# Running the layer change's first batch inside attention, and moving zero fills and first loads

**Profiler page.** How to read it: one execution, slowest core, us unless ns; L and a number is a source line. 1 busy time by engine, 2 the same in 40 slices (tenths; PEclk the granted TensorE clock), 3 DMA queues, 4 the chain that set the end, 5 groups by cost and what they waited for, 6 DMA issues and landing times. The chain is left out here.

```text
span 1121.7 us, 25027 instructions
## 1 busy us (share of the span) xinstructions
PE 903.5 (81%) x9405; PEld 476.4 (42%) x9406; DVE 828.7 (74%) x1738; ACT 702.4 (63%) x1431; POOL 263.4 (23%) x230
## 2 busy tenths in 40 slices
PE   3789869799999999999881788768999889859960
PEld 2455534233333333333321556543444444438750
DVE  2555239799999999999603566549999999918785
ACT  1443312688888888888770333348899999937741
POOL 3554410000000000000002445540144443004553
PEclk9899975899999999999996888868899999969985
DMA  6457586733322223430006569779355542066626
GB/s 205 157 209 235 179 227 106 180 73 84 78 63 61 60 63 72 93 68 13 12 11 208 160 238 298 247 210 224 57 124 101 103 82 50 13 191 203 205 100 224
DMA packets 133510, 148.30 MB, mean 132 GB/s; under 512 B 19293, under 2 KB 94634, under 8 KB 132752
## 3 DMA queue, kind: packets, MB, share of 16 engines
q1 hardware_dynamic: 130064, 141.71, 46.8%
q0 software_dynamic: 3328, 4.99, 1.5%
HBM read 77.83 MB, written 69.54 MB: 131 GB/s over the span
## 5 line engine op out<-in xcount | busy, mean ns | idle before, releaser
L641 ACT ACTIVATE probsB<-psB 128x512 f32<-128x512 f32 (+2 forms) x640 | 309.8, 566 | 106.7 <-PE psB L710 86.8
L620 DVE TENSOR_REDUCE mxB<-psB 128x1 f32<-128x512 f32 (+2 forms) x448 | 259.9, 642 | 18.9 <-PE psB L681 18.1
L703 PE MATMUL psB<-qB,kB 64*128 64x512 bf16 (+3 forms) x768 | 207.7, 331 | 30.1 <-ACT probsB L641 21.1
L674 PE MATMUL psB<-kB,qB 64*128 64x512 bf16 (+3 forms) x768 | 220.9, 346 | 11.0 <-DMA hide_laterB<-hide_later 10.2
L741 PE MATMUL psB<-probsB,vB 128*32 128x512 f32 (+3 forms) x1536 | 165.0, 502 | 0.5 <-ACT probsB L641 0.5
L1540 ACT ACTIVATE psD<-psD 128x896 f32<-128x896 f32 (+2 forms) x192 | 153.5, 799 | 16.6 <-PE psD L1592 15.9
L703 PEld LDWEIGHTS psB<-qB,kB 64*128 64x128 bf16 x768 | 67.3, 94 | 185.7 <-ACT probsB L641 163.8
L1473 DVE TENSOR_REDUCE sumsD<-psD 128x1 f32<-128x128 f32 (+3 forms) x256 | 113.2, 481 | 13.6 <-DMA rankR<-rank 8.4
L681 PE MATMUL psB<-hideB,chooseB 64*128 64x128 bf16 (+1 forms) x1024 | 117.8, 211 | 0.0
L1592 PE MATMUL psD<-kD,qD 64*128 64x512 bf16 (+3 forms) x384 | 103.7, 345 | 15.3 <-POOL onesD L1515 4.3
L620 DVE TENSOR_REDUCE mx2B<-psB 128x1 f32<-128x384 f32 (+2 forms) x192 | 105.3, 594 | 14.5 <-PE psB L681 12.6
(11 more groups left out here) (196 smaller groups left out, 1499.0 us busy)
## 6 DMA issues: line engine op xcount, KB each, us to landing
v<-vaugA SPq DMA_DIRECT2D x4, 2048.0 KB, 7.6
vB<-v SPq DMA_DIRECT2D x16, 512.0 KB
qB<-q SPq DMA_DIRECT2D x32, 200.0 KB
kB<-k SPq DMA_DIRECT2D x32, 200.0 KB
qD<-q SPq DMA_DIRECT2D x32, 192.0 KB
kD<-k SPq DMA_DIRECT2D x32, 192.0 KB
back<-emptyB SPq DMA_DIRECT2D x16, 256.0 KB, 4.2
o<-outB SPq DMA_DIRECT2D x128, 32.0 KB, 1.9
```

What stands on the lines that cost most here:

```text
L620: nc.vector.tensor_reduce(dst, src, AX.X, ALU.max).then_inc(max_read, 1)
L641: nc.scalar.activation(probs[:, n % DEEP, 0:w], st[n % BANKS][:, 0:w], ACT.Exp, scale=DH ** -0.5).then_inc(exp_done, 1)
L674: ins = nc.tensor.matmul(bank[:, to:to + w], q[half[r], s, hq // 2, t * P:t * P + P], k[half[r], s, hq // 2, HALF * c:HALF * c + w], start ...
L703: ins = nc.tensor.matmul(bank[:, to:to + w], k[half[r], s, hq // 2, jt * P:jt * P + P], q[half[r], s, hq // 2, i0:i0 + w], start=True, sto ...
```

**Old kernel.**

| | before |
|---|---|
| device time, median of 3 | 1119.53 us (1117.35 to 1120.46) |
| profiled execution | 1123.53 us, span 1121.7 us |
| TensorE busy | 903.5 us, 81% |
| VectorE busy | 828.7 us, 74% |
| ScalarE busy | 702.4 us, 63% |
| GpSimd busy | 263.4 us, 23% |
| granted TensorE clock, mean | 0.899 of full |

**Computes.**

```python
xn = layernorm(x)
s = attention(rope(xn @ Wq), rope(xn @ Wk), xn @ Wv, causal=True) @ Wo   # layer 0
g = silu(ffn(xn))                       # W1, gelu, W2, with low-rank terms made from 16 rows of xn
x = x + s * g
xn = layernorm(x)
s = silu(xn @ Wg) * rms(retention(xn @ Wq1, xn @ Wk1, xn @ Wv1))         # layer 1
g = silu(moe(xn))                       # 8 experts, top 2, capacity 614 rows each
x = x + s * g
```

**Modification.** The q and k tiles are now one pair for both layers. VectorE clears them in the first stage, with one memset before the first batch's products and one inside it; the 16 zero transfers are gone, and GpSimd clears the same tiles again in the layer change. The layer change's constants, buffers and first batch move into attention: the sums of batches 0 to 2 are loaded and inverted there, and in the last group TensorE does batch 0's output projection at step 2 and its transposes at step 20, with VectorE, GpSimd and ScalarE doing the rest of the chain. Batch 3's sums are inverted in the layer change while its first batch is projected. Retention requests the first three experts' weights eight banks before its end, and their rows two banks before its end. The experts' result rows use the memory of the q and k tiles.

```diff
@@ project_and_ffn
-                zeros = aug[0:ROWS - ROWS0, 0, :].rearrange("p (a f) -> p a f", a=2)
-                for t in (groups.q, groups.k):
-                    for half in range(2):
-                        for s in range(QUADS):
-                            sp.dma_start(t[ROWS * half + ROWS0:ROWS * half + ROWS, s], zeros).then_inc(groups.zeroed, 16)
                 sp.wait_ge(xn_ready, NT)
                 load(lambda a: a[1:2])
...
                 normalise(turn(None, 0))
+                groups.clear(nc.vector, groups.q)
...
                         ins.then_inc(w_ready, 1)
+                        if not last and i == 0:
+                            groups.clear(nc.vector, groups.k)
                         rope(1)
@@ attention
+                load_second(second.sources(A, 0)[0:1])
...
+                    if x == 1:
+                        for dst, src in second.consts():
+                            sp.dma_start(dst[:], A[src]).then_inc(g2["const"], 16)
+                        sp.dma_start(second.b_router[:, :], A["b_router"].broadcast_to((P, NE))).then_inc(g2["const"], 16)
+                    if x in (QUADS, 2 * QUADS, 3 * QUADS):
+                        load_dens(x // QUADS - 1)
                     store(x, 0)
                     if x + 1 < NQ:
                         sp.wait_ge(max_read, place_of[x + 1, None] + 1)
                         place(x + 1)
+                        if x == SCALED - 1:
+                            store_rden(0)
+                    else:
+                        for b in range(1, B - 1):
+                            store_rden(b)
+                        sp.wait_ge(g2["rden_stored"], 16 * (B - 1))
+                        sp.wait_ge(g2["x1_ready"], 2)
+                        load_second(second.sources(A, 1))
+                        sp.wait_ge(g2["xn_ready"], NT)
+                        for name, held in (("x1", second.x1), ("xn1", second.xn)):
+                            sp.dma_start(A[name][0].rearrange("p (t c) -> p t c", c=D), held[:, :, :]).then_inc(g2["x1_stored"], 16)
                     store(x, 1)
+                    if x == SCALED:
+                        sp.wait_ge(g2["rden_stored"], 16)
+                        load_second(second.sources(A, 0)[1:])
...
+                def output_projection():
+                    pe.wait_ge(g2["const"], 16 * 7)
+                    pe.wait_ge(max_read, len(order))
+                    for t in range(NT):
+                        if t % 4 == 0:
+                            pe.wait_ge(g2["head_ready"], t // 4 + 1)
+                        ins = nc.tensor.matmul(ps[:, t // 4, (t % 4) * P:(t % 4) * P + P], second.headT[:, t * P:t * P + P],
+                                               second.w_out[:, :], start=True, stop=True)
+                        if t % 4 == 3:
+                            ins.then_inc(g2["s_done"], 1)
+
+                def turn_rows():
+                    for t in range(NT):
+                        pe.wait_ge(g2["xn_ready"], t + 1)
+                        ins = nc.tensor.transpose(ps[:, t // 4, (t % 4) * P:(t % 4) * P + P], second.xn[:, t, :], ident[:, :])
+                        if t % 4 == 3:
+                            ins.then_inc(g2["turned"], 1)
...
                             products(*waiting.pop(0))
+                        if x == NQ - 1 and e == PROJECT_AT:
+                            output_projection()
+                        if x == NQ - 1 and e == TURN_AT:
+                            turn_rows()
@@ between_layers
-                first = turn(None, 0)
-                heads(first)
-                residual(first)
-                normalise(first)
...
-                output_projection(turn(None, 0))
-                transposes(turn(None, 0))
@@ retention
                 for n in range(BANKS + 1):
+                    if n == BANKS - 8:
+                        expert.load_ident(sp, A)
+                        for e in range(BUFS):
+                            expert.load_weights(sp, A, e)
+                    if n == BANKS - 2:
+                        sp.wait_ge(scattered, 16 * 2 * NT * B)
+                        for e in range(BUFS):
+                            expert.load_x(sp, A, e)
@@ experts_and_finish
-                sp.dma_start(ident[:, :], A["ident"]).then_inc(x_in[0], 16)
-                load_x(0)
-                load_weights(0)
                 load_retention(0)
-                for e in range(1, BUFS):
-                    load_x(e)
-                    load_weights(e)
                 load_retention(1)
```

More of the change, by code:

```diff
@@ L93 @@
 class Groups:
[L96 to L104, removed]
@@ L106, in load, with __init__, clear @@
-    def load(self, sp, A, b, s):
+    def __init__(self, m):
+        self.q, self.k = m.sb("q_groups", [P, QUADS, 2, S], BF16), m.sb("k_groups", [P, QUADS, 2, S], BF16)
+        self.zeroed = m.sem("groups_zeroed")
+        self.loaded = [m.sem(f"groups_loaded{s}") for s in range(QUADS)]
+    def clear(self, engine, t):
+        engine.memset(t[:, :, :, :].rearrange("p s a f -> p (s a f)").bitcast(F32), 0.0).then_inc(self.zeroed, 1)
+    def load(self, sp, A, layer, b, s):
+        rows = (ROWS0, AUG)[layer]
@@ L107, in load, with __init__, consts, sources @@
         for half in range(2):
-            r = slice(ROWS * half, ROWS * half + self.rows)
-            for dst, src in ((self.q, A[self.names[0]]), (self.k, A[self.names[1]])):
+            r = slice(ROWS * half, ROWS * half + rows)
+            for dst, src in ((self.q, A[f"q{layer}"]), (self.k, A[f"k{layer}"])):
                 sp.dma_start(dst[r, s], src[b, 4 * s + half:4 * s + half + 3:2].rearrange("a r s -> r a s")).then_inc(self.loaded[s], 16)
+class SecondLayer:
+    def __init__(self, m):
+        self.w_out, self.w_proj, self.w_vg = m.sb("w_outC", [P, D]), m.sb("w_projC", [P, 4, P]), m.sb("w_vgC", [P, 2, P])
+        self.w_router, self.b_router = m.sb("w_routerC", [P, NE]), m.sb("b_routerC", [P, NE])
+        self.ident, self.same_head = m.sb("identC", [P, P]), m.sb("same_headC", [P, P])
+        self.tables = m.sb("tablesC", [P, 4, S])
+        self.eps, self.power, self.warm = m.sb("epsC", [P, NT]), m.sb("powC", [P, NT]), m.sb("warmC", [P, NT])
+        self.den, self.rden = m.sb("denC", [P, B, P]), m.sb("rdenC", [P, B, P])
+        self.oT, self.scale = m.sb("oTC", [P, S]), m.sb("scaleC", [P, S])
+        self.x, self.u, self.gate = m.sb("xC", [P, NT, D]), m.sb("uC", [P, NT, D]), m.sb("gateC", [P, NT, D])
+        self.headT, self.x1 = m.sb("headTC", [P, S]), m.sb("x1C", [P, NT, D])
+        self.stat, self.mom, self.held = m.sb("statC", [P, NT, 6]), m.sb("momC", [P, NT, 2]), m.sb("heldC", [P, 1])
+        self.var, self.rstd = m.sb("varC", [P, NT]), m.sb("rstdC", [P, NT])
+        self.xn, self.xnT = m.sb("xnC", [P, NT, D]), m.sb("xnTC", [P, 2, S])
+        names = ("const init den_loaded rden_ready rden_stored in_loaded gated head_ready s_done x1_half x1_ready stats "
+                 "moments var_ready rstd_ready xn_ready turned xnT_ready x1_stored").split()
+        self.sems = {n: m.sem(n + "C") for n in names}
+    def consts(self):
+        return [(self.w_out, "w_outT"), (self.w_proj, "w_proj1"), (self.w_router, "w_routerT"), (self.w_vg, "w_vg1"),
+                (self.tables, "tables1"), (self.same_head, "same_head")]
+    def sources(self, A, b):
+        return [(self.u[:, :, :], A["u"][b + 1].rearrange("(t p) c -> p t c", p=P)),
+                (self.x[:, :, :], A["x"][b].rearrange("(t p) c -> p t c", p=P)),
+                (self.oT[:, :], A["o0"][b, :, 0:DH, :]),
+                (self.scale[:, :], A["rden"][b][:, None, :].broadcast_to((H, DH, S)))]
@@ new lines, with __init__, load_ident, load_x @@
+class ExpertBuffers:
+    def __init__(self, m):
+        self.ident = m.sb("identE", [P, P])
+        self.x = m.sb("xE", [P, BUFS, SLOT_TILES, ROW])
+        self.fc1, self.fc2 = m.sb("fc1E", [P, BUFS, FF]), m.sb("fc2E", [P, BUFS, FC, D])
+        self.b1, self.b2, self.ls = m.sb("b1E", [P, BUFS, FC]), m.sb("b2E", [P, BUFS, D]), m.sb("lsE", [P, BUFS, D])
+        self.x_in, self.w_in = ([m.sem(f"{n}E{i}") for i in range(BUFS)] for n in ("x_in", "w_in"))
+    def load_ident(self, sp, A):
+        sp.dma_start(self.ident[:, :], A["ident"]).then_inc(self.x_in[0], 16)
+    def load_x(self, sp, A, e):
+        sp.dma_start(self.x[:, e % BUFS], A["slot_x"][e * SLOTS:(e + 1) * SLOTS, :].rearrange("(t p) c -> p t c", p=P)
+                     ).then_inc(self.x_in[e % BUFS], 16)
+    def load_weights(self, sp, A, e):
+        i = e % BUFS
+        for dst, src in ((self.fc1[:, i, :], A["fc1T"][e]), (self.b1[:, i, :], A["fc1_b"][e]), (self.fc2[:, i], A["fc2T"][e]),
+                         (self.b2[:, i, :], A["fc2_b"][e:e + 1].broadcast_to((P, D))),
+                         (self.ls[:, i, :], A["ls"][e:e + 1].broadcast_to((P, D)))):
+            sp.dma_start(dst, src).then_inc(self.w_in[i], 16)
@@ L471, in _, with attention @@
                 pair(B // 2 - 1, True)
```

(104 more changed lines are left out.)

110 lines of the change are left out of this document (40 added, 70 removed).

**After the run.** New time over old: 0.964, so faster.

The changed kernel takes 1077.47 us (median of 4 runs, 1075.25 to 1083.73) against 1118.55 us for the kernel before (median of 4, 1117.35 to 1120.46): a ratio of 0.964, 95% interval 0.9594 to 0.9687, so 41 us less. The prediction was 1079 us in a range of 1069 to 1090. The profiled execution of the changed kernel is the slowest of its four (1083.73 us), with a span of 1081.9 us; its gain over the trace before is 39.8 us.

The account below looks back on a forecast made before the run. The prediction saw the gain in three joints between stages, where engines idle behind transfers; the attention loop, ScalarE busy 13.07 of 15 us, keeps its work. Sum: 1119.5 - 9 - 25 - 6.5 = 1079 us, range 1069 to 1090.

Parts of the forecast that it names:

- Of 32.4 us about 4 stay.: Between attention's end and the next stage's first projection, all but the stage boundary moves into attention's last group.
- The inserted work costs attention a few us: Attention's last group: products and transposes 2 to 4 us, two copies 1.2, waiting for normalised rows perhaps 1.
- net of 25 us: Joint between attention and layer change: 25 us saved after the work inserted into attention is paid for.
- The first stage saves 9 us: First stage: without zero transfers ahead of batch 1's x, the rope starts at about 19.5 instead of 29.7 us.
- the second memset: First stage: VectorE's second clearing, estimated at 3.8 us, runs while TensorE projects the second half.
- The experts start 7.5 us earlier, less 1 us: Joint between retention and experts: preloading saves 7.5 us, less about 1 for 19 more requests on retention's store queue.
- The way to the other side: Attention's last group and retention: TensorE waits for batch 0's chain, requests delay stores; 1123 us, chance of slower 0.01.

**Why the prediction was right.**

The main cause is the joint between attention and the layer change. Before the change TensorE's first projection there came 32.9 us after attention's last copy, behind a stage boundary, a chain of dependent transfers (sums loaded, inverted, stored, loaded again spread over the partitions) and batch 0's chain of computation; after it, 4.3 us. With that part alone undone, and TensorE waiting there for the output weights alone as before, the kernel took 1103.19 us, against 1077.47 with it: 25.7 us of the 41. The prediction had 25.

- **"Of 32.4 us about 4 stay."** Right: 3.8 us from the end of the copy (583.68) to the first projection (587.44). Only the boundary is left (3.5 us in both kernels). The rest fitted into attention because VectorE had been idle for its last 35 us, and the DMA engines were hardly loaded there (a share of 0.04 before). With the loads kept early and the computation put back late the gap was 17.9 us, so that loads and computation are worth about half each.
- **The inserted work costs attention a few us.** Right in size, but the figure did not follow from its terms. The prediction put TensorE's products and transposes at 2 to 4 us, two copies at 1.2 and a wait at perhaps 1, so 4.2 to 6.2 together, yet its net of 25 us leaves 3.4 of the 28.4 gained at the joint. Attention took 402.6 us instead of 398.6. Its last group alone, where the work went in, took 40.4 instead of 35.1, 5.3 us more; the groups before it were 1.3 us shorter in this trace, which is no more than two executions of the same code differ. So that the net of 25 came out so closely (28.6 - 4.0 = 24.6) is partly luck. The parts were read partly wrong. The sixteen projections took 2.05 us, the transposes 1.79 in the changed kernel's trace, 1.09 at full clock, and TensorE did not wait for the normalised rows, which were ready at 564.85 us, 3.4 us ahead of the transposes. What took the place of that wait was TensorE's clock: at about the same granted clock (0.87 and 0.88) the last group took 41.2 us with the chain and 38.6 without, so the chain costs about 2.6 us. The rest goes with a granted clock of 0.92 in the changed kernel's last group, where it was 1.00 in the kernel before. The prediction had no term for that, and why the clock fell stays open.
- **The first stage saves 9 us.** Right: attention's first exponential came 8.6 us earlier, and the first rope at 19.55 us, forecast for 19.5. The mechanism was also right: with only batch 1's x requested ahead of the sixteen zero transfers, all of which still ran, x was there at 17.09 us, and attention began 10.4 us earlier. The wait was the program order of the one engine that issues transfers: sixteen requests held it for 13.8 us, while x took 4.7 us from its request to its use. The Trainium skill, page "DMA: Bandwidth & Descriptors", section "Issuing engines are not separate DMA queues", says that spreading requests over engines saves only the time that the sequencer needs to start them, usually small beside the transfer; here it was most of the wait, which fell from 13.5 to 2.6 us by the order alone, and the measurement decides. One step missed a little: the second memset was forecast to fit under TensorE's second projection. The projection ended at 26.45 us and the memset at 28.37, so the memset gave back 1.9 us; it took 3.47 us, not 3.8. It accounts for the step from 10.2 us at the first rope to 8.6 at attention's start; the prediction went from 10.2 to 9 without giving a reason.
- **The experts start 7.5 us earlier, less 1 us because 19 more requests share the queue with retention's stores.** The first half was right: 14.8 us of gap became 7.4, and with the loads put back it was 14.9. The second was not seen: retention took 231.2 to 232.2 us in four kernels with the requests, and 231.2, 233.5 and 234.4 in three without. The changed kernel's own 237.7 us lies outside both, at a lower granted clock in its first 40 us (0.67, the other seven 0.71 to 0.77) and behind that (0.95 against 0.97 to 0.98).
- **The way to the other side that the prediction named**, that TensorE would wait long for batch 0's chain and retention's stores be held up, did not come about: neither wait appears in the trace.
- The experts' stage was 3.0 us shorter in the changed trace, which the sum did not have. It is not the change's: with the loads back late the stage took 83.3 us, and the kernel before with only x's request moved took 82.7, with the same experts' code as the 86.2. This and retention's 3.3 us the other way are no more than one execution differs from another.

So the sum held: 8.6 + 28.6 - 4.0 + 7.4 = 40.6 us from the three joints, and 39.8 between the two spans. With the parts undone one at a time it is 7.4 + 25.7 + 4.9 = 38.0 us by the medians, against 9, 25 and 6.5 in the prediction.

**What to carry to other kernels.**

Look at the joints between stages first: the time from the last instruction of one stage to the first large product of the next, and whether what fills it is transfers that could have been requested earlier or a short dependent chain that mostly idle engines could run in the tail of the stage before. Price the chain by what it takes of the busy engine there (3.1 us of TensorE at full clock for 13.6 us of joint), not by its length, and leave room for the clock, whose fall cost up to 3.5 us here. And where a load arrives late, look at the issuing engine's program order before replacing anything: moving one request ahead of sixteen gained 12.5 us in the medians and 10.4 in the traces, with no other edit.

**What the runs showed of the hardware.**

In the traces of six of the eight kernels TensorE's clock fell from its full level (2.4 GHz, granted clock 1.00) to the lower one (1.2 GHz, 0.50) in or just before attention's last group, although TensorE's longest wait there was 1.7 us, the same as in the kernel before, where the clock stayed at 1.00. The other one where it stayed is the kernel before with only x's request moved. The windows of 5 us of the kernel with loads and chain put back into the layer change, its waits mended (stretch, length, busy time of TensorE, its weight loads, VectorE, ScalarE and GpSimd, then granted clock, DMA share and GB/s):

```profile
535.00:540.00 5.00, 3.29 (x40) 1.29 (x40) 4.33 (x9) 3.08 (x7) 0.00 (x0) 0.98 0.12 28
540.00:545.00 5.00, 4.84 (x26) 0.89 (x18) 0.00 (x0) 2.11 (x5) 0.00 (x0) 0.50 0.01 3
545.00:550.00 5.00, 4.68 (x40) 2.04 (x36) 0.00 (x0) 2.56 (x6) 0.00 (x0) 0.50 0.01 3
550.00:555.00 5.00, 4.51 (x47) 1.58 (x50) 0.00 (x0) 4.38 (x10) 0.00 (x0) 1.00 0.00 0
```

The last group of the kernel before ran at 1.00 throughout (first line below), and that of the changed kernel at 0.92 on average (second line):

```profile
552.70:588.00 35.30, 29.98 (x305) 10.33 (x297) 0.17 (x1) 27.72 (x59) 0.00 (x0) 1.00 0.04 10
```

```profile
542.70:584.00 41.30, 36.10 (x330) 14.16 (x329) 10.04 (x34) 28.89 (x61) 1.85 (x2) 0.92 0.32 87
```

From VectorE's last work for the softmax maxima to the last copy, this group took 35.1 us at a clock of 1.00 (two kernels), 38.6 and 38.7 us at 0.86 to 0.87 with nothing of the chain's arithmetic in it (chain put back, with and without the early loads), and 41.2 us at 0.88 with the whole chain (two kernels: zero rows back; experts' loads back). So the hidden chain costs about 2.5 us and a fall of the clock about 3.5. The changed kernel took 40.4 us at 0.92, and the one with the first batch put back, its waits not mended, 36.3 us at 0.95.

The Trainium skill, page "TensorE: Matmul & The Clock Gate", Part 1, says that the throttled state is the default and that activity releases it. After the boundary the trace agrees: in the changed kernel the first eight projections of the layer change took 6.76 us behind 4.42 us of idle time, at a granted clock of 0.50, and the next eight 3.60 us at 1.00. In the kernel before, where the output products and transposes came first, the first eight (from 620.61 us) took 4.66 us; so the early start gave back about 2 us in this trace, and 0.6 in that of the kernel with the zero rows back (5.25 us). In attention's last group TensorE's same instructions ran at either level: the two kernels with the first batch put back have the same attention code, and their last groups took 36.3 us at 0.95 and 38.7 at 0.87. No run here settles what decided it. Executions of one kernel differed in mean granted clock as in time, if loosely: the changed kernel's took 1083.73 and 1079.41 us at 0.907 and 0.908, and 1075.54 and 1075.25 us at 0.916 and 0.914.
